# A soft mixture of experts rebuilt as one unrolled pipeline over all batches, with late transposes

## What was changed

The whole body of `soft_mixture` is replaced. The three blocks become one, with all loops unrolled. Dispatch and combine units alternate; TensorE transposes each unit two scores later; there are three buffers of exponentials and of scores instead of two. A dispatch unit is transposed and divided in one product with a diagonal matrix of the inverse sums, instead of a VectorE scaling followed by a transpose. The next batch's normalization is computed in closed form from the statistics, with one power on GpSimd, and applied by ScalarE; the gain is folded into the slots. The experts use the loaded weights directly and keep the second layer's weights stationary against all four batches. The results are transposed once for each batch, and the mixing product gives token rows, which are normalized out of PSUM and stored in halves. Its core, without the removed lines (printed above):

```diff
@@ soft_mixture @@
+BY_SLOTS = lambda u: u % 2 == 0
+EXPS_UP_TO = [sum(1 if BY_SLOTS(v % UNITS) else 2 for v in range(i + 1)) for i in range(ALL_UNITS)]
+LAST_A = UNITS - 2
+LAG = 2
...
+        xn = both("xn", [P, NB, D])
+        diag = both("diag", [P, P])
+        exps = [sb(f"exps{i}", [P, SEQ]) for i in range(3)]
+        logits = [ctx.enter_context(nc.psum_tensor(f"s_logits{i}", [P, SEQ], F32)) for i in range(3)]
+        tr = [ctx.enter_context(nc.psum_tensor(f"s_tr{i}", [P, HALF], F32)) for i in range(2)]
+        up = [logits[i][:].rearrange("p (h n) -> p h n", h=S_HB) for i in range(2)]
+        mix = [logits[i][:].rearrange("p (t n) -> p t n", t=NB) for i in range(2)]
...
+                def score(i):
+                    b, u = divmod(i, UNITS)
+                    if i == 0:
+                        pe.wait_ge(sn_lo, 1)
+                    if u == 0:
+                        use_read(pe, "input", b, 1)
+                    if i >= 3:
+                        pe.wait_ge(exp_done, EXPS_UP_TO[i - 3])
+                    xT = (xT_hi[b % 2], xT_lo[b % 2])
+                    for c in range(2):
+                        if BY_SLOTS(u):
+                            a = [t[:, u // 2 * P:(u // 2 + 1) * P] for t in snT]
+                            r = [t[:, c * HALF:(c + 1) * HALF] for t in xT]
+                        else:
+                            blk = u // 2 * 2 + c
+                            a = [t[:, blk * P:(blk + 1) * P] for t in xT]
+                            r = [t[:] for t in snT]
+                        for n, (l, m) in enumerate(split_passes(a, r)):
+                            last = pe.matmul(logits[i % 3][:, c * HALF:(c + 1) * HALF], l, m, start=n == 0, stop=n == 2)
+                    last.then_inc(lg_done, 1)
+                def turn(j):
+                    b, u = divmod(j, UNITS)
+                    if BY_SLOTS(u):
+                        pe.wait_ge(diag_ready, b * UNITS_A + u // 2 + 1)
+                    else:
+                        pe.wait_ge(exp_done, EXPS_UP_TO[j])
+                    for half in range(2):
+                        k = T_USE_AT["unit", j, half]
+                        bank_free(k)
+                        for t in range(4):
+                            piece = exps[j % 3][:, (half * 4 + t) * P:(half * 4 + t + 1) * P]
+                            to = tr[k % 2][:, t * P:(t + 1) * P]
+                            if BY_SLOTS(u):
+                                last = pe.matmul(to, piece, diag[u // 2 % 2][:], start=True, stop=True)
+                                last = pe.transpose(to, piece, g.ident[:])
+                        last.then_inc(filled, 1)
+                def mix_slots(b):
+                    k = T_USE_AT["slots", b, 0]
+                    bank_free(k)
+                    for half in range(2):
+                        use_read(pe, "unit", b * UNITS + LAST_A, half)
+                    for t in range(NB):
+                        last = pe.matmul(tr[k % 2][:], xn[b % 2][:, t, :], dispatch[:, t, :], start=t == 0, stop=t == NB - 1)
+                    last.then_inc(filled, 1)
+                def raise_(e):
+                    if e == 0:
+                        pe.wait_ge(weights_loaded, 7 * 16)
+                        pe.wait_ge(exp_done, EXPS_UP_TO[-1])
+                        use_read(pe, "slots", BATCH - 1, 0)
+                    for h in range(S_HB):
+                        last = pe.matmul(up[e % 2][:, h, :], w1[:, e, h * P:(h + 1) * P], slotsT[:, e], start=True, stop=True)
+                        if h % 2:
+                            last.then_inc(up_done, 1)
+                def lower(e):
+                    pe.wait_ge(gelu_done, (e + 1) * S_HB)
+                    if e >= 2:
+                        pe.wait_ge(eo_kept, e - 1)
+                    for h in range(S_HB):
+                        last = pe.matmul(down[e % 2], w2[:, e, h, :], hT[e % 2][:, h, :], start=h == 0, stop=h == S_HB - 1)
+                    last.then_inc(down_done, 1)
...
+                def mix_out(b):
+                    use_read(pe, "experts", b, 0)
+                    if b >= 2:
+                        pe.wait_ge(y_normed, 2 * (b - 1))
+                    for blk in range(NB):
+                        for q in range(SB):
+                            last = pe.matmul(mix[b % 2][:, blk, :], combine[:, q, (b * NB + blk) * P:(b * NB + blk + 1) * P],
+                                             eo[b][:, q, :], start=q == 0, stop=q == SB - 1)
...
+                for i in range(ALL_UNITS + LAG):
+                    if i < ALL_UNITS:
+                        score(i)
+                    if i >= LAG:
+                        b, u = divmod(i - LAG, UNITS)
+                        turn(i - LAG)
+                        if u == UNITS_A and b + 1 < BATCH:
+                            turn_input(b + 1)
+                        if u == UNITS - 1:
+                            mix_slots(b)
+                raise_(0)
+                for e in range(SE):
+                    if e + 1 < SE:
+                        raise_(e + 1)
...
+                def normalize(b):
+                    act.wait_ge(offset_ready, b + 1)
+                    for t in range(NB):
+                        last = act.activation(xn[b % 2][:, t, :], x_of(b)[:, t, :], ACT.Identity, scale=factor[:, t:t + 1],
+                                              bias=offset[:, t:t + 1])
+                    last.then_inc(x_normed, 1)
...
+                def keep_slots(b):
+                    k = T_USE_AT["slots", b, 0]
+                    act.wait_ge(filled, k + 1)
+                    act.activation(slotsT[:, :, b, :], tr[k % 2][:].rearrange("p (e s) -> p e s", e=SE), ACT.Identity,
+                                   scale=gamma_col[:]).then_inc(read_act, 1)
...
+                def normalize_mixed(b):
+                    act.wait_ge(offset_ready, BATCH + b + 1)
+                    if b >= 2:
+                        act.wait_ge(x_done, 2 * (b - 1))
+                    for half in range(2):
+                        for t in range(half * NB // 2, (half + 1) * NB // 2):
+                            last = act.activation(mixed[b % 2][:, t, :], mix[b % 2][:, t, :], ACT.Identity,
+                                                  scale=factor[:, t:t + 1], bias=offset[:, t:t + 1])
+                        last.then_inc(y_normed, 1)
...
+                for i in range(ALL_UNITS + LAG):
+                    b, u = divmod(i, UNITS)
+                    if i < ALL_UNITS:
+                        exponentials(i)
+                    if u == UNITS_A and b + 1 < BATCH:
+                        normalize(b + 1)
+                    if i >= LAG:
+                        b, u = divmod(i - LAG, UNITS)
+                        move(i - LAG)
+                        if u == UNITS_A and b + 1 < BATCH:
+                            keep_input(b + 1)
+                        if u == UNITS - 1:
+                            keep_slots(b)
...
+                def invert(i):
+                    b, u = divmod(i, UNITS)
+                    dve.wait_ge(exp_done, EXPS_UP_TO[i])
+                    if BY_SLOTS(u):
+                        a = u // 2
+                        own.did(dve.reciprocal(inv_d[:, a:a + 1], sums[:, a:a + 1]))
+                        own.settle()
+                        dve.tensor_scalar(diag[a % 2][:], g.ident[:], inv_d[:, a:a + 1], None, ALU.mult).then_inc(diag_ready, 1)
+                    else:
+                        n, blk = UNITS_A + u // 2 * 2, b * NB + u // 2 * 2
+                        own.did(dve.reciprocal(inv_c[:, blk:blk + 2], sums[:, n:n + 2]))
...
+                def keep_expert(e):
+                    dve.wait_ge(down_done, e + 1)
+                    dve.tensor_scalar(eoT[:, e // 2, :, e % 2 * SS:(e % 2 + 1) * SS],
+                                      down[e % 2].rearrange("p (b s) -> p b s", b=BATCH), b2[:, e:e + 1], None,
+                                      ALU.add).then_inc(eo_kept, 1)
+                def norm_of_mixed(b):
+                    for half in range(2):
+                        dve.wait_ge(mix_done, 2 * b + half + 1)
+                        statistics(lambda t: mix[b % 2][:, t, :], range(half * NB // 2, (half + 1) * NB // 2))
+                    if b:
+                        dve.wait_ge(y_normed, 2 * b)
+                    inv = inv_c[:, b * NB:(b + 1) * NB]
+                    own.did(dve.scalar_tensor_tensor(spare[:], inv, 1.0 / D, inv, ALU.mult, ALU.mult))
+                    moments()
+                    own.did(dve.tensor_tensor(square[:], square[:], spare[:], ALU.mult))
+                    own.settle()
+                    dve.tensor_scalar(inner[:], square[:], LN_EPS, None, ALU.add).then_inc(inner_ready, 1)
+                def offset_of_mixed(b):
+                    inv = inv_c[:, b * NB:(b + 1) * NB]
+                    dve.wait_ge(factor_ready, BATCH + b + 1)
```

(173 more changed lines are left out.)

388 lines of the change are left out of this document (145 added, 243 removed).

## The computation

```python
def _L1_ffn_ref(x, norm_gamma, slot_norm_gamma, slot_embeds, w1, b1, w2, b2):
    def rmsnorm(x, gamma):
        n = jnp.linalg.norm(x, axis=-1, keepdims=True)
        return x / jnp.maximum(n, 1e-12) * SCALE * gamma
    xn = rmsnorm(x, norm_gamma)
    sn = rmsnorm(slot_embeds, slot_norm_gamma)
    logits = jnp.einsum('bnd,esd->bnes', xn, sn)
    dispatch = jax.nn.softmax(logits, axis=1)
    b, n, e, s = logits.shape
    combine = jax.nn.softmax(logits.reshape(b, n, e * s), axis=-1)
    slots = jnp.einsum('bnd,bnes->besd', xn, dispatch)
    h = jnp.einsum('besd,edh->besh', slots, w1) + b1[None, :, None, :]
    h = jax.nn.gelu(h, approximate=False)
    eo = jnp.einsum('besh,ehd->besd', h, w2) + b2[None, :, None, :]
    eo = eo.reshape(b, e * s, DIM)
    out = jnp.einsum('bmd,bnm->bnd', eo, combine)
    return out
...
x = x + _layernorm(_L1_ffn_ref(_layernorm(x, axis=-1), ...), axis=-1)
```

## The kernel as it stood

| what | value |
|---|---|
| time, median of 3 runs | 2577.03 us (2573.85 to 2578.04) |
| the profiled execution: its time, its span | 2578.42 us, 2576.7 us |
| TensorE matmul, VectorE, ScalarE, GpSimd busy in the whole span | 87%, 60%, 47%, 37% |
| preparation of the soft mixture (first load issued to first score) | 2266.5 to 2297.2 us |
| four batches of units | 2297.2 to 2477.7 us |
| experts | 2477.7 to 2525.1 us |
| mixing, norm, residual | 2525.1 to 2573.1 us |
| last store | 2573.1 to 2576.7 us |

### Profiler output for the unedited kernel

One profiled execution on the slowest core, in us unless ns is written; L12 is line 12 of the kernel. 1 busy time (PEld: TensorE's weight loads), 2 busy tenths in 40 slices (PEclk: granted clock), 3 DMA queues, 4 the chain that ended last, 5 costly groups with the idle time before them and its releaser, 6 DMA issues. The chain is left out here.

```text
span 2576.7 us, 41691 instructions
## 1 busy us (share of the span) xinstructions
PE 2253.3 (87%) x15308; PEld 1404.8 (55%) x15308; DVE 1542.7 (60%) x3383; ACT 1219.0 (47%) x1733; POOL 955.4 (37%) x925
## 2 busy tenths in 40 slices
PE   5999999999999999946999997499999988836686
PEld 2555565556555655435888886234444455524474
DVE  3677667775876577634566667454554556456534
ACT  2555536554555455401333322277778765613241
POOL 0777757775777577810000001232232211000001
PEclk9999999999999999965999999599999999968798
DMA  2000000000000000020000000000000000020001
GB/s 71 1 1 1 1 1 1 1 1 1 1 1 1 1 1 1 1 62 0 0 0 0 0 0 0 6 1 1 1 1 1 1 1 1 2 76 0 0 1 33
DMA packets 35461, 18.03 MB, mean 7 GB/s; under 512 B 15322, under 2 KB 33124, under 8 KB 35300
## 3 DMA queue, kind: packets, MB, share of 16 engines
q1 hardware_dynamic: 35300, 15.86, 2.4%
HBM read 13.76 MB, written 2.10 MB: 6 GB/s over the span
## 5 line engine op out<-in xcount | busy, mean ns | idle before, releaser
L311 POOL TENSOR_TENSOR a_first<-a_first,a_ring 128x512 f32<-128x512 f32 (+3 forms) x352 | 558.4, 1586 | 141.6 <-ACT a_ring L556 106.2
L1591 ACT ACTIVATE g_probsT<-g_s_ps 128x1024 f32<-128x1024 f32 (+2 forms) x448 | 369.0, 868 | 142.6 <-PE g_s_ps L1460 88.5
L556 ACT ACTIVATE a_ring<-a_st 128x768 f32<-128x768 f32 (+1 forms) x256 | 234.6, 916 | 262.7 <-PE a_st L463 262.7
L478 PE MATMUL a_o_ps<-a_ring,a_v 128*64 128x512 f32 (+3 forms) x1280 | 249.3, 485 | 3.6 <-POOL a_ring L293 3.6
L645 DVE RECIPROCAL a_row_inv<-a_row_inv 128x512 f32<-128x512 f32 x64 | 213.8, 3342 | 16.8 <-ACT a_row_inv L544 16.8
L1045 ACT ACTIVATE m_silu<-m_up,m_bias 128x512 f32<-128x512 f32 x160 | 110.1, 688 | 238.8 <-PE m_up L1012 238.8
L623 DVE TENSOR_REDUCE a_part_max<-a_mx 128x2 f32<-128x1024 f32 x128 | 156.5, 1222 | 104.2 <-PE a_mx L434 101.1
L1012 PE MATMUL m_up<-m_xT_hi,m_w_hl 128*128 x640 | 211.9, 402 | 7.1 <-DVE m_glu L1061 4.3
L1491 PE MATMUL g_o_ps<-g_probsT,g_values 128*32 128x512 f32 (+5 forms) x2688 | 211.4, 427 | 5.2 <-POOL g_probsT L1343 5.0
L1460 PE MATMUL g_s_ps<-g_qT,g_kT 64*128 64x512 f32 (+3 forms) x896 | 175.1, 439 | 27.1 <-ACT g_probsT L1591 21.6
L630 DVE CUSTOM_DVE_ANT_0 a_masked<-a_mx,mask_wide,a_part_max 128x256 bf16<-128x256 f32 (+3 forms) x256 | 128.3, 548 | 92.3 <-PE a_mx L434 91.9
(11 more groups left out here) (285 smaller groups left out, 4202.2 us busy)
## 6 DMA issues: line engine op xcount, KB each, us to landing
m_w<-in_L_ffn_rw SPq DMA_DIRECT2D x2, 1024.0 KB, 7.9
s_w<-in_L_ffn_w SPq DMA_DIRECT2D x1, 2048.0 KB, 10.4
s_w<-in_L_ffn_w SPq DMA_DIRECT2D x4, 512.0 KB, 10.3
out_x<-x SPq DMA_DIRECT2D x4, 512.0 KB, 3.2
m_w<-in_L_ffn_rw SPq DMA_DIRECT2D x2, 512.0 KB, 7.6
x<-in_L_attn_x SPq DMA_DIRECT2D x1, 512.0 KB, 4.0
a_outT<-in_L_attn_w_q SPq DMA_DIRECT2D x1, 512.0 KB, 4.8
a_outT<-in_L_attn_w_k SPq DMA_DIRECT2D x1, 512.0 KB, 5.5
```

The source lines that it names most:

```text
L311: pool.tensor_tensor(total[:, h, q:q + w], total[:, h, q:q + w], probs_of(n, u)[:, h, off:off + w], ALU.add).then_inc(added, 1)
L478: last = pe.matmul(o_ps[rows_of(h), first_q:first_q + w], v_half[n // 4 % 2][:, j, head:head + A_HD], probs_of(n, u)[:, h, off:off + w], s ...
L556: act.activation(probs_of(n, u)[:, :, 0:w], st_ps[u % 2][:, :, 0:w], ACT.Exp).then_inc(exp_done, 1)
L1591: act.activation(out, src.rearrange("p k (j n) -> p k j n", j=at_once), ACT.Exp, scale=float(HD) ** -0.5).then_inc(exp_done, 1)
```

## Timing with the edit

Run time went down by 2.4%.

The changed kernel takes 2514.34 us (median of 4 runs, 2511.87 to 2518.45), the kernel before 2577.53 us (2573.85 to 2581.01): a ratio of 0.9757, with a 95% interval of 0.9738 to 0.9776, or 63 us less. The profiled execution took 2515.14 us and spans 2513.4 us.

The account below looks back on a forecast made before the run. With latencies hidden, TensorE's own work was taken to set the batches' time. Savings of 53 us (batches), about 15 (preparation), 14 (experts) and 9 (mixing) made minus 91 us: 2486 us, range 2468 to 2506.

Parts of the forecast that it names:

- Preparation: Preparation ahead of the four batches: loses its second norm, square sum and serial order, saving about 15 of 30.7 us.
- Four batches: Dispatch and combine units: maximum and exponential hidden, 30 us a batch, 127 us in all instead of 180, minus 53.
- the ramp: Four batches: 6 us for the ramp and the last slots, on top of about 121 us for four batches.
- stalls between ScalarE's norm and its copies: ScalarE's new norm against its copies: some stalls could take back 5 to 15 us of the saving.
- a possible gain of the same size: A tighter pipeline could give as much as the stalls could take back, 5 to 15 us.
- Diagonal product: Dispatch units in the batches: a full float32 product of about 2.0 us, 16 such instructions having taken 2.03 us.
- Experts: Experts: second layer falls from 3.71 to about 1.8 us, copies and barrier go; 33 us instead of 47.5, minus 14.
- Mixing: Mixing: products 30 us for four batches, 3 at the start, 6 at the end; 39 us instead of 48, minus 9.
- the tail after the last product: End of the mixing: 6 us.
- the strongest rival: Dense products at half clock: TensorE's 121, 30 and 28 us double, kernel near 2665 us; slower was given 0.02.

## Afterwards

### Why the forecast named the right direction and missed the size

The forecast was 2486 us, 91 less, with a range of 2468 to 2506; the time was 2514.34 us, 63 less. The main cause of the miss is the order of ScalarE's work in the four batches: each copy that frees a PSUM bank (the memory that TensorE writes) stood behind exponentials that weren't ready, and TensorE waited 27.8 us for these copies. With the copies put first and nothing else changed, the batches took 29.2 us less. By parts:

- Preparation: 15 us less were forecast, 14.9 were measured. The second norm and the serial order fell away as forecast.
- Four batches: this is the step that failed. It said that with two units of delay the maximum and the exponential are hidden, so that TensorE's own work of 30 us a batch, 127 us with the ramp, sets the time. They took 158.7 us, 21.7 less than before and not 53. TensorE waited 27.8 us for ScalarE's copies of the transposed units, because in ScalarE's program each copy stands behind the exponentials of the newest unit, and these wait for VectorE's maximum. The exponentials were hidden from TensorE as such; what they held up was the copy behind them. With ScalarE's copy moved ahead of the exponentials, and nothing else changed, the four batches took 129.5 us and the kernel 2482.29 us (0.966 of the kernel before, against 0.9757): the sum of work was right to 2.5 us, and what it left out was the order on ScalarE. In part that closeness is luck, as two terms were off in opposite directions: in that run a score took 1.47 us to the next product and not 1.24 (the time in which its weight loads were issued), and a diagonal product 1.70 us to the next score and not 2.0.
- The forecast named stalls between ScalarE's norm and its copies as 5 to 15 us. It sought them at the norm, and set them off against a possible gain of the same size; they stood in every pair of one dispatch and one combine unit, with a norm or without (6.8 to 7.0 us without one, where TensorE's work is 5.4 to 5.5).
- Diagonal product: its busy time was read rightly, 2.02 us for 16 instructions, but over the four batches it doesn't come out as time. With the scaling back on VectorE and plain transposes they took 159.5 us instead of 158.7: 3.4 us less in the last batch, and 3.8 more in the three that make the next batch's norm.
- Experts: 14 us less were forecast and 17.7 measured. The second layer fell to 1.73 us an expert as read (two starts 3.45 us apart hold a first and a second layer); eight times the 1.9 us that it took off there are already 15 us, so the forecast of 14 left nothing for the copies, the barrier and the table loads, which brought about 3.
- Mixing: 9 us less were forecast and 6.8 measured. The products went as forecast, 30.8 us from the first to the end of the last against 30, and the 3 us forecast for the start fell away. What was mis-sized is the tail after the last product, 10.4 us and not 6. The products took about 7.3 us a batch, but the additions of the batches follow each other 8.6 us apart, as the lines below show, because statistics, power, norm and addition form one chain through VectorE, GpSimd and ScalarE, and VectorE takes the next batch's statistics only after the last addition. So the chain falls behind the products. This is read from the trace and was not tried alone.
- The clock: the forecast named as the strongest rival that the dense products are granted only half the clock. That did not come; the clock in the batches rose from 0.84 to 0.95.

Lines of the changed kernel's mixing (timeline, three additions and the last chain):

```profile
2491.41 0.69 DVE L2252 TENSOR_TENSOR x<-x,s_xn 128x512 f32<-128x512 f32 x1 [1.57 <-ACT s_xn L2123]
...
2500.01 0.69 DVE L2252 TENSOR_TENSOR x<-x,s_xn 128x512 f32<-128x512 f32 x1 [1.57 <-ACT s_xn L2123]
...
2502.01 1.67 DVE L2159 BATCH_NORM_STATS2 s_stats<-s_logits 128x6 f32<-128x128 f32 x8
...
2505.01 1.64 POOL L1919 TENSOR_TENSOR s_factor<-s_inner,minus_half 128x8 f32<-128x8 f32 x1 [6.97 <-DVE s_inner L2239]
...
2507.08 2.90 ACT L2123 ACTIVATE s_xn<-s_logits,s_offset,s_factor 128x128 f32<-128x128 f32 x8 [5.71 <-DVE s_offset L2246]
2508.62 0.69 DVE L2252 TENSOR_TENSOR x<-x,s_xn 128x512 f32<-128x512 f32 x1 [1.57 <-ACT s_xn L2123]
```

Why the kernel got faster at all, then: of the 63 us, 21.7 are from the batches, 17.7 from the experts, 14.9 from the preparation and 6.8 from the mixing; the other 2.2 are an earlier start and a shorter last store. In the batches nothing of the gain is left without the second score of delay: with the transposes one score late, and VectorE's order as it was, they took 183.0 us, more than the 180.4 of the kernel before, and the kernel 2539.38 us. In the experts it is one stationary load against all four batches: with the second layer split by batch again they took 44.5 us instead of 29.8, and the kernel 2529.51 us. The shares of preparation and mixing are read from the two traces and were not tried alone.

That a ready copy stands behind an unready exponential is seen in the changed kernel's timeline: the 16 instructions of a diagonal product were issued from 2328.34 us on, the first half of them, by an estimate, in 0.9 us; ScalarE idled for 1.96 us until VectorE's maximum was there, made the exponentials at 2329.80, and copied that half only at 2330.91. The Trainium skill says in TensorE: Matmul & The Clock Gate, in the table at its head, that ScalarE's, VectorE's and GpSimd's queues are strictly first in, first out. The trace agrees.

### What to carry to other kernels

Depth in one engine's program isn't enough to hide a latency: write down for each engine what stands ahead of the instruction that frees a buffer, and put what is ready (the copy out of the bank) ahead of what still has to wait (the exponentials). The sum of the bottleneck engine's work is the time only if no loop through the others is longer; here it was 6.8 to 7.0 us for a pair of units against 5.5, and one moved call brought 29 us, more than the whole rebuild had brought in that part. And taking work off an engine that waits can bring nothing: here 6.6 us less of busy time on TensorE came back as 7.3 us more of waits.

### What the runs showed of the hardware

- Waits went with a lower clock, but not by their sum alone. In the four batches TensorE's mean granted clock was 0.98 with 6.8 us of idle time (ScalarE's copies first; it was 1.00 from 2282 us on), 0.95 and 0.97 with 29.1 and 29.7 us (two profiles of the same batches), and 0.90 with 31.3 us (the dispatch units of a batch first, then its combine units) and with 44.1 us (transposes one score late). Between 0.98 and 0.90 the same 665 instructions were busy 122.7 and 138.9 us. What sets the clock between 29 and 31 us of idle time was not tried.
- The same wait was followed by either level of the clock. With plain transposes in place of the diagonal products, TensorE waited 3.1 us three times behind ScalarE's norm. After one of these waits the clock was 0.50 from 2341.40 to 2345.70 us, the lower of the two levels (1.2 and 2.4 GHz), and eight transposes took 1.94 us; after the other two they took 1.06.
- A float32 product of a 128-column stationary block is two instructions, and fewer moving columns than 128 brought nothing: with 64 each took 0.110 us (32 in 3.52 us, from one start to the next), with 128 it took 0.106 to 0.111 (16 in 1.70 to 1.78 us). With 256 it took 0.216 (8 in 1.73 us).
- Eight normalizations of 128x128 from SBUF on ScalarE, with scale and bias from columns, hold the engine for 3.18 us, 0.4 each, more than two maxima of 1024 columns on VectorE (2.45). The Trainium skill, in ScalarE: Activation LUTs, What ACT_TABLE_LOAD costs, has prices for an activation with such operands; an estimate from them, with 93 ns of overlap, is 0.39 us each, and the trace agrees.
- Identical code ahead of the stage took 2258.1 to 2269.4 us in eight profiled executions, a spread as large as some of the effects here.
